# ScalarE normalises the rows that are transposed, VectorE forms only their shift, and the merge order is set anew

## The chip, the cores and the metric

The kernel runs on one core of a Trainium2 chip. The metric is the device time of one execution in microseconds (us), the median of several runs. Engines are named as the profile names them: PE is TensorE's matmul, PEld its weight load, DVE is VectorE, ACT is ScalarE, POOL is GpSimd, SP is SyncE, which here only issues transfers.

## The reference

The input x is 16 batches of 512 rows of 128 numbers, float32. Six sublayers follow each other; each reads a layer norm of x and adds to x:

```python
def _layernorm(x, axis=-1, eps=1e-05):
    m = jnp.mean(x, axis=axis, keepdims=True)
    v = jnp.var(x, axis=axis, keepdims=True)
    return (x - m) / jnp.sqrt(v + eps)

x = L0_attn_x
x = x + 0.5 * _L0_ffn_ref(_layernorm(x), ...)     # gated experts: 8, top 2
x = x + _L0_attn_ref(_layernorm(x), ...)          # causal attention, one head of 128
x = x + 0.5 * _L0_ffn_ref(_layernorm(x), ...)
x = x + 0.5 * _L1_ffn_ref(_layernorm(x), ...)     # rmsnorm, 16 heads of 8 with rope, rmsnorm, 4 experts
x = x + _L1_attn_ref(_layernorm(x), ...)          # linear attention, no softmax
x = x + 0.5 * _L1_ffn_ref(_layernorm(x), ...)
```

`_L1_ffn_ref` holds two sublayers of its own: attention with 16 query heads on 4 key heads, behind an rmsnorm, and a mixture of 4 experts behind another rmsnorm.

## The kernel before

**Tiling.** One batch is a tile of 128 partitions by 4 blocks of 128 columns (T = 4 row blocks). Batches are worked on in two streams, s = 0 and 1, each with its own buffers and its own half of the eight PSUM banks. A batch passes through eight stages: ffn, attn0, ffn, pre, heads, moe, linear, pre, heads, moe. The stage pre makes queries and keys of the 16-head attention, heads is that attention (scores, maxima, exponentials, weighted sums), moe its output projection and the four experts.

**Order.** Every engine runs one fixed list of instructions in order. Each stage is a Python generator for each engine, cut into ticks by `yield`. The function `weave` merges the ticks of the two streams by a weight for each tick (`FFN_W`, `MOE_W`, `HEADS_W` and so on): it always takes the tick whose stream has walked the shorter distance. All engines merge by the same weights, so a weight decides on all five engines at once what stands before what. A loop of eight turns works off two batches a turn; in the profile a steady turn is 464 to 468 us. The streams are offset, so that while one is in heads the other is in ffn, attn0, linear or pre, and while one is in moe the other is in ffn, linear or pre.

**The front.** Each stage but heads starts with a function called front, 16 times in a turn. DVE takes statistics of the four row blocks (L1156, L1160), adds the constant (L1164, in pre L1166 too, in moe L1168 and L1169), and signals `sums_ready`. POOL raises to the power -1/2 (L1058, `roots`) and signals `rstd_ready`. DVE then normalises the four blocks, one instruction each: L1180 subtracts the mean and multiplies by the root, where there is a layer norm; L1183 only multiplies, in moe. The result is XN, or XR where it goes into an rmsnorm too. In pre both are formed: XR, which is transposed, and then XN, which moe adds much later. The last of the four signals `normed`. PE transposes the blocks (L577), ACT copies the result to xT (L883), and the first matmul of the stage reads xT. Three ticks hold this on every engine. PE fills them with matmuls on zeros (`keep_warm`, L592, as many as the table `WARM` says) so that its clock does not fall.

**Beside the front.** In heads DVE reduces each block of scores to its maxima (L1401, nmax); PE writes the scores of three or four units ahead (L783, L784), and waits for the reduction that empties a bank. In moe, ACT makes tanh and a copy of each unit (L944, L947), DVE multiplies (L1342), POOL multiplies again (L1089, 128 x 512 from two SBUF tiles), and PE does L733, L739 and L751.

The lines that signal and wait around the front:

```python
dve.wait_ge(rstd_ready[s].sem, rstd_ready[s].at(f, 1))    # DVE, ahead of L1180
pe.wait_ge(normed[s].sem, normed[s].at(f, 1))             # PE, ahead of L577
act.wait_ge(turned[s].sem, turned[s].at(f, 1))            # ACT, ahead of L883
```

## Time and profile before

| what | value |
|---|---|
| median of 3 runs | 3803.87 us (3802.83 to 3807.02) |
| the profiled execution | 3806.99 us, of which the span is 3805.1 us |
| granted TensorE clock, mean | 0.959 of full speed |
| busy, share of the span | PE 87%, DVE 68%, ACT 44%, POOL 33% |
| fronts | 128, of which 96 with a layer norm and 32 in moe |
| matmuls on zeros | 480 |

The profile times every instruction of one execution. A row of a group gives the line, the engine, the operation, what it writes and reads, the count, the busy time, the mean time of one instruction in ns, and the idle time of the engine just before it with who ended it. Rows of the timeline give a start in us from the span's start and a length; "x4" merges four instructions. Consecutive instructions of one engine overlap by about 0.1 us, so four normalisations of 0.34 us take 1.12 us.

### The profile page before, as it was taken

To read this page: it belongs to the slowest core of one execution; us is meant where nothing else is said; L and a number is where in the kernel's file an instruction comes from. 1 tells how busy PE (TensorE), PEld (TensorE's weight loads), DVE (VectorE), ACT (ScalarE), POOL (GpSimd) and SP (SyncE) were. 2 spreads that over 40 slices of the span, in tenths; PEclk is the share of its full clock that TensorE was granted. 3 is DMA by queue.
4 is the path that set the end of the run, shared out by engine and by line. 5 is a ranking of instruction groups with operands and counts; after the bars stand their busy time and mean duration, and the time that the engine had idled before them with its cause. 6 is when DMAs were issued, how large, how long until landed. Compare 5 with 4: busy or idle time off the path is not lost.

```text
span 3805.1 us, 72572 instructions
## 1 busy us (share of the span) xinstructions
PE 3319.7 (87%) x21293; PEld 1989.2 (52%) x21508; DVE 2606.3 (68%) x7331; ACT 1670.3 (44%) x3059; POOL 1268.6 (33%) x2337
## 2 busy tenths in 40 slices
PE   6788898889898998989989899897988979889897
PEld 4454555455554555545555455554555545555454
DVE  4676766757677576775767757777667675677764
ACT  2436344354443543445435444354443444434534
POOL 4224332343223432234322343233422334233333
PEclk8899999999999999999999999999999999999998
DMA  2110100101101011020110201101001010010110
GB/s 58 23 24 21 23 7 21 42 2 24 27 2 43 2 24 26 2 43 2 24 26 3 43 1 24 26 7 38 6 19 27 19 26 12 13 23 20 21 23 4
DMA packets 62097, 78.06 MB, mean 21 GB/s; under 512 B 8264, under 2 KB 55888, under 8 KB 60048
## 3 DMA queue, kind: packets, MB, share of 16 engines
q1 hardware_dynamic: 59760, 71.55, 8.8%
q8 instruction: 186, 3.05, 0.3%
q14 instruction: 231, 1.89, 0.2%
q10 hardware_dynamic: 1920, 1.57, 0.1%
HBM read 9.13 MB, written 4.19 MB: 4 GB/s over the span
## 4 chain that ended last, share of the span: by engine, by line
PE 61%; DVE 21%; issue 8%; POOL 4%; ACT 4%; DMA 1%; ACTq 1%; DVEq 1%; POOLq 0%; SPq 0%
PE bank L739 8%; PE bank L835 7%; PE bank L733 7%; DVE nmax L1401 6%; PE bank L751 6%; PE bank L821 5%; PE bank L619 5%; PE bank L629 5%; PE bank L783 3%; PE bank L577 3%; DVE stats L1156 2%; PE bank L784 2%; DVE work L1342 1%; POOL roots L1058 1%; ACT work L988 1%
## 5 line engine op out<-in xcount | busy, mean ns | idle before, releaser
L1401 DVE TENSOR_REDUCE nmax<-bank 128x1 f32<-128x512 f32 (+3 forms) x1408 | 841.5, 636 | 242.3 <-PE bank L784 228.7
L988 ACT ACTIVATE work<-bank 128x512 f32<-128x512 f32 x1280 | 727.1, 601 | 491.1 <-PE bank L821 363.1
L1124 POOL TENSOR_SCALAR_AFFINE_SELECT work<-work 128x256 f32<-128x256 f32 (+1 forms) x1280 | 468.9, 370 | 1032.5 <-ACT work L988 1018.9
L1089 POOL TENSOR_TENSOR work<-work 128x512 f32<-128x512 f32 x384 | 513.3, 1340 | 673.3 <-DVE work L1342 528.1
L821 PE MATMUL bank<-Qs,Ks 128*128 128x256 bf16 (+3 forms) x1928 | 429.6, 300 | 97.9 <-DVE nmax L1401 85.5
L1342 DVE SCALAR_TENSOR_TENSOR work<-work,bank 128x512 f32<-128x512 f32 x384 | 262.7, 684 | 320.9 <-PE bank L739 302.0
L751 PEld LDWEIGHTS bank<-w,work 128*128 128x128 f32 x3072 | 391.3, 191 | 152.4 <-issue 126.8
L783 PE MATMUL bank<-Ks,Qs 128*128 128x128 bf16 (+2 forms) x1536 | 389.5, 287 | 89.4 <-DVE nmax L1401 62.6
L733 PE MATMUL bank<-xT,w 128*128 128x512 f32 x768 | 414.6, 622 | 17.8 <-ACT work L947 14.8
L944 ACT ACTIVATE work<-bank 128x512 f32<-128x512 f32 x384 | 228.4, 595 | 448.2 <-PE bank L733 447.7
L739 PE MATMUL bank<-xT,w 128*128 128x512 f32 x768 | 405.3, 610 | 22.2 <-DVE work L1342 22.1
L751 PE MATMUL bank<-w,work 128*128 128x128 f32 x3072 | 404.6, 276 | 12.8 <-POOL work L1089 11.5
L835 PE MATMUL bank<-work,Vp 128*32 128x512 f32 (+3 forms) x4096 | 362.5, 449 | 31.2 <-POOL work L1124 31.2
L784 PE MATMUL bank<-Kd,Qs 128*128 128x128 bf16 x2048 | 360.6, 226 | 5.9 <-DVE nmax L1401 5.1
L1058 POOL TENSOR_TENSOR roots<-sums,minus_half 128x4 f32<-128x4 f32 (+1 forms) x128 | 149.4, 1167 | 546.1 <-DVE sums L1169 230.8
L892 ACT ACTIVATE work<-bank,b 128x512 f32<-128x512 f32 x256 | 176.0, 688 | 313.7 <-PE bank L619 311.1
L783 PEld LDWEIGHTS bank<-Ks,Qs 128*128 128x128 bf16 x1536 | 154.2, 102 | 289.1 <-DVE nmax L1401 115.8
L629 PEld LDWEIGHTS bank<-W,work 128*128 128x128 f32 x2048 | 261.9, 193 | 79.4 <-issue 58.0
L821 PEld LDWEIGHTS bank<-Qs,Ks 128*128 128x128 bf16 x2048 | 165.3, 98 | 260.3 <-DVE nmax L1401 134.4
L1241 DVE SCALAR_TENSOR_TENSOR X<-bank,wroute,X 128x128 f32<-128x128 f32 x960 | 266.8, 342 | 29.5 <-PE bank L629 20.1
L619 PE MATMUL bank<-xT,W 128*128 128x512 f32 x512 | 282.7, 636 | 0.4
L629 PE MATMUL bank<-W,work 128*128 128x128 f32 x2048 | 277.5, 279 | 5.3 <-DVE X L1241 3.7
(161 smaller groups left out, 4134.6 us busy)
## 6 DMA issues: line engine op xcount, KB each, us to landing
Qs<-Qs SPq DMA_DIRECT2D x64, 288.0 KB
Qs<-q_part SPq DMA_DIRECT2D x96, 128.0 KB
Ks<-k_part SPq DMA_DIRECT2D x288, 32.0 KB
Kd<-Ks SPq DMA_DIRECT2D x32, 216.0 KB
Qs<-Qs SPq DMA_DIRECT2D x64, 96.0 KB
Xin<-in_x SPq DMA_DIRECT2D x16, 256.0 KB, 5.5
out_x<-X SPq DMA_DIRECT2D x16, 256.0 KB, 2.3
w<-in_w SPq DMA_DIRECT2D x3, 768.0 KB, 6.2
```

The lines of the kernel that those rows point to most:

```text
L619: mm(bank[:, S0[s] + e % 2, :], W1[:, e, :], x, start=True, stop=True).then_inc(z_ready[s].sem, 1)
L629: i = mm(bank[:, (Y1, Y0)[d % 2][s], t * P:(t + 1) * P], hT[s][:, d % 2, t * P:(t + 1) * P], W2[:, d, :], start=True, stop=True)
L733: mm(bank[:, S0[s], :], w13[:, 0, e, c * P:(c + 1) * P], x, start=True, stop=True)\
L739: mm(bank[:, S1[s], :], w13[:, 1, e, c * P:(c + 1) * P], x, start=True, stop=True)\
L751: i = mm(bank[:, (Y1, Y0)[e % 2][s], t * P:(t + 1) * P], gT[s][:, u % GR, t * P:(t + 1) * P], w2[:, e, c, :], start=(c == 0 and t == 0), s ...
L783: mm(bank[:, b, c * w:c * w + t * P], q, Ks[s][:, g, 0:t * P], start=True, stop=True)
L821: i = mm(bank[:, b, col:col + (T - q0) * P], Ks[s][:, g, kt * P:(kt + 1) * P], Qs[s][:, g * REP + j, q0 * P:], start=True, stop=True)
L835: i = mm(bank[32 * j:32 * j + 32, AV[s], q0 * P:], Vp[s][:, kt, g, :], E[s][:, (g * TU + u) % RING, col:col + (T - q0) * P], start=(kt == ...
L988: A(E[s][:, m % RING, :], bank[:, ring_bank(("t", (g, u)), s), :], ACT.Exp, scale=float(HD) ** -0.5).then_inc(e_ready[s].sem, 1)
L1089: G.tensor_tensor(gT[s][:, u % GR, :], upT[s][:, u % 2, :], h1T[s][:, u % 2, :], ALU.mult)\
L1124: G.affine_select(out=v, in_=v, compare_op=ALU.is_ge, fill=0.0, base=0, pattern=pat, channel_multiplier=-1).then_inc(e_masked[s].sem, 1)
L1401: V_.tensor_reduce(nmax[s][:, g % 2, heads[0]:heads[0] + c, t], src, AX_X, ALU.max, negate=True).then_inc(mx_used[s].sem, 1)
```

## The change

ACT's front gets the normalisation in its second tick: four activations that read the rows and write XR or XN, with the root as scale and, where there is a layer norm, a shift as bias (function Identity; Copy in moe). The shift is minus mean times root; DVE forms it after `rstd_ready` in one instruction of 128 x 4 or, in pre, 128 x 8, into a new tile `centre`, and signals `centre_ready`, for which ACT waits. In moe ACT waits for POOL's `rstd_ready` itself. The XN of pre, which is not transposed, stays on DVE and moves one tick later. Some weights of FFN_W, MOE_W and HEADS_W are other numbers, and `WARM` asks for more matmuls on zeros: one more in each ffn, linear and pre, and four in place of one ahead of heads, two of them behind another wait (`q_stacked`).

```diff
-    FFN_W = [3.5, 3.82, 3] + [1.38] * 8 + [1.49, 0.49, 2.49, 1.38, 1.38, 0.65, 1.38, 1.1, 1.38, 1.79, 3.19, 2.08]
+    FFN_W = [3.5, 3.82, 3] + [1.38] * 8 + [1.07, 0.91, 2.49, 0.98, 1.38, 0.23, 1.8, 1.1, 1.38, 2.19, 3.19, 2.08]
...
-    HEADS_W = [19.5] + [0.78] * 11 + [1.3] * 54
+    HEADS_W = [19.5, 0.23] + [0.78] * 10 + [1.85] + [1.3] * 53
...
-    WARM = dict(ffn=(0, 4, 2), attn0=(2, 0, 0), linear=(4, 3, 1), moe=(0, 0, 0), pre=(1, 2, 0), out=(0,), heads=(1, 0))
+    WARM = dict(ffn=(1, 4, 2), attn0=(2, 0, 0), linear=(5, 3, 1), moe=(0, 0, 0), pre=(1, 3, 0), out=(0,), heads=(2, 2))
...
+        centre = pair("centre", [P, 2, T])
...
-            def front(f, s):
-                yield
+            def front(f, s, src, layer, root):
+                yield
+                dst, kind = (XR if root else XN)[s], 1 if root else 0
+                if layer:
+                    act.wait_ge(centre_ready[s].sem, centre_ready[s].at(layer_front(f), 1))
+                else:
+                    act.wait_ge(rstd_ready[s].sem, rstd_ready[s].at(f, 1))
+                for t in range(T):
+                    if layer:
+                        i = A(dst[:, t, :], src[:, t, :], ACT.Identity, bias=centre[s][:, kind, t:t + 1],
+                              scale=roots[s][:, kind, t:t + 1])
+                    else:
+                        i = A(dst[:, t, :], src[:, t, :], ACT.Copy, scale=roots[s][:, kind, t:t + 1])
+                i.then_inc(normed[s].sem, 1)
                 yield
                 act.wait_ge(turned[s].sem, turned[s].at(f, 1))
...
                 i.then_inc(sums_ready[s].sem, 1)
                 yield
-                dve.wait_ge(rstd_ready[s].sem, rstd_ready[s].at(f, 1))
-                for k, dst in ((1, XR), (0, XN)):
...
+                if layer:
+                    dve.wait_ge(rstd_ready[s].sem, rstd_ready[s].at(f, 1))
+                    kinds = slice(0, 2 if root else 1)
+                    V_.scalar_tensor_tensor(out=centre[s][:, kinds, :], in0=roots[s][:, kinds, :], scalar=-1.0,
+                                            in1=mean.unsqueeze(1).to_broadcast([P, 2 if root else 1, T]),
+                                            op0=ALU.mult, op1=ALU.mult).then_inc(centre_ready[s].sem, 1)
+                yield
+                if layer and root:
                     for t in range(T):
...
+                        i = V_.tensor_scalar(XN[s][:, t, :], src[:, t, :], mean[:, t:t + 1], roots[s][:, 0, t:t + 1],
+                                             ALU.subtract, ALU.mult)
+                    own(i)
                 yield
```

What the weights and the code move is seen in the lists of the engines. In the rows below the number behind a name is the stream; the new kernel's line numbers are some higher (L783 is L789, L1401 is L1415, L944 is L962, L883 is L901).

TensorE, where stream 0 starts heads (Ks, Kd, Qs) and stream 1 its ffn (xT, Wg) in the first turn; before:

```order
L783 MATMUL bank<-Ks_0,Qs_0 128x128
L784 MATMUL bank<-Kd_0,Qs_0 128x128
L592 MATMUL bank<-zeros,identb 128x512 x2
L577 MATMUL bank<-ident,XN_1 128x128 x4
L783 MATMUL bank<-Ks_0,Qs_0 128x128
L784 MATMUL bank<-Kd_0,Qs_0 128x128
L783 MATMUL bank<-Ks_0,Qs_0 128x128
L784 MATMUL bank<-Kd_0,Qs_0 128x128 x5
L613 MATMUL bank<-Wg,xT_1 128x8 x4
```

The same place in the changed kernel:

```order
L789 MATMUL bank<-Ks_0,Qs_0 128x128
L790 MATMUL bank<-Kd_0,Qs_0 128x128
L789 MATMUL bank<-Ks_0,Qs_0 128x128
L790 MATMUL bank<-Kd_0,Qs_0 128x128
L598 MATMUL bank<-zeros,identb 128x512 x2
L583 MATMUL bank<-ident,XN_1 128x128 x4
L790 MATMUL bank<-Kd_0,Qs_0 128x128 x4
L789 MATMUL bank<-Ks_0,Qs_0 128x384
L790 MATMUL bank<-Kd_0,Qs_0 128x128
L619 MATMUL bank<-Wg,xT_1 128x8 x4
```

A score unit of this part is two pairs of L783 and L784, and the last unit of a key head is four of L784. Before, nine of the eleven units of the first key head stood ahead of the transposes of XN_1; now ten stand there, and only the last one is behind.

VectorE at the same place, from the statistics of the ffn front on; before:

```order
L1156 BN_STATS stats_1<-Xin_1 128x6 x4
L1160 BN_AGGR mv_1<-stats_1 128x2 x4
L1164 TENSOR_SCALAR sums_1<-mv_1 128x4
L1401 TENSOR_REDUCE nmax_0<-bank 128x1 x5
L1180 TENSOR_SCALAR XN_1<-Xin_1,mv_1,roots_1 128x128 x4
L1401 TENSOR_REDUCE nmax_0<-bank 128x1 x3
L1401 TENSOR_REDUCE nmax_0<-bank 128x2 x2
L1401 TENSOR_REDUCE nmax_0<-bank 128x4
```

The same place in the changed kernel:

```order
L1174 BN_STATS stats_1<-Xin_1 128x6 x4
L1178 BN_AGGR mv_1<-stats_1 128x2 x4
L1182 TENSOR_SCALAR sums_1<-mv_1 128x4
L1415 TENSOR_REDUCE nmax_0<-bank 128x1 x6
L1194 SCALAR_TENSOR_TENSOR centre_1<-roots_1,mv_1 128x4
L1415 TENSOR_REDUCE nmax_0<-bank 128x1 x2
L1415 TENSOR_REDUCE nmax_0<-bank 128x2 x2
L1415 TENSOR_REDUCE nmax_0<-bank 128x4
```

The four normalisations have gone, and in their place stands the one small instruction that forms the shift, behind six reductions of heads and not five.

ScalarE, where stream 1 is in moe (work_1) and stream 0 starts pre (xT_0), in the first turn; before:

```order
L944 ACTIVATE work_1<-bank 128x512
L947 ACTIVATE work_1<-bank 128x512
L944 ACTIVATE work_1<-bank 128x512
L947 ACTIVATE work_1<-bank 128x512
L883 ACTIVATE xT_0<-bank 128x512
L944 ACTIVATE work_1<-bank 128x512
L947 ACTIVATE work_1<-bank 128x512
```

The same place in the changed kernel:

```order
L962 ACTIVATE work_1<-bank 128x512
L965 ACTIVATE work_1<-bank 128x512
L894 ACTIVATE XR_0<-X_0,centre_0,roots_0 128x128 x4
L962 ACTIVATE work_1<-bank 128x512
L965 ACTIVATE work_1<-bank 128x512
L901 ACTIVATE xT_0<-bank 128x512
L962 ACTIVATE work_1<-bank 128x512
L965 ACTIVATE work_1<-bank 128x512
```

The four activations that write XR_0 stand ahead of a pair of moe's activations of the other stream, and the copy to xT_0 stands behind that pair.

## Rows read from the trace of the kernel before

**Rows 1.** Page, part 1: busy us (share of the span) and instruction count of each engine.

```profile
PE 3319.7 (87%) x21293; PEld 1989.2 (52%) x21508; DVE 2606.3 (68%) x7331; ACT 1670.3 (44%) x3059; POOL 1268.6 (33%) x2337
```

**Rows 2.** Page, part 4: shares of the chain that ended last, by engine.

```profile
PE 61%; DVE 21%; issue 8%; POOL 4%; ACT 4%; DMA 1%; ACTq 1%; DVEq 1%; POOLq 0%; SPq 0%
```

**Rows 3.** Windows, two turns: length, busy (count) PE PEld DVE ACT POOL, PEclk, DMA, GB/s.

```profile
1507.96:1975.13 467.17, 412.96 (x2661) 247.07 (x2688) 324.93 (x916) 208.39 (x382) 154.20 (x288) 0.96 0.09 20
...
2442.78:2906.44 463.66, 407.45 (x2661) 243.77 (x2688) 324.89 (x916) 208.48 (x382) 154.19 (x288) 0.98 0.09 20
```

**Rows 4.** Groups by line and form: what, count | busy us, mean ns | idle before.

```profile
L1180 DVE TENSOR_SCALAR XN<-X,mv,roots 128x128 f32<-128x128 f32 x320 | 92.1, 348 | 37.7 <-POOL roots L1058 37.7
...
L1180 DVE TENSOR_SCALAR XR<-X,mv,roots 128x128 f32<-128x128 f32 x128 | 62.3, 546 | 6.2 <-POOL roots L1058 5.4
...
L1183 DVE TENSOR_SCALAR XR<-Y,roots 128x128 f32<-128x128 f32 x128 | 27.8, 281 | 3.3 <-POOL roots L1058 3.1
...
L1169 DVE SCALAR_TENSOR_TENSOR sums<-rsq,mv 128x4 f32<-128x4 f32 x32 | 5.2, 162 | 1.1
...
L1204 DVE TENSOR_TENSOR tie<-tie,rank 128x16 f32<-128x16 f32 x64 | 44.7, 699 | 2.2
...
L925 ACT ACTIVATE gram<-bank 128x128 f32<-128x128 f32 x16 | 4.4, 278 | 17.0 <-PE bank L691 17.0
...
L944 ACT ACTIVATE work<-bank 128x512 f32<-128x512 f32 x384 | 228.4, 595 | 448.2 <-PE bank L733 447.7
...
L892 ACT ACTIVATE work<-bank,b 128x512 f32<-128x512 f32 x256 | 176.0, 688 | 313.7 <-PE bank L619 311.1 <-PE bank L629 1.8
...
L957 ACT ACTIVATE q_part<-work 128x512 bf16<-128x512 f32 x32 | 20.2, 631 | 5.5 <-DVE work L1364 5.5
...
L592 PE MATMUL bank<-zeros,identb 128*128 128x512 bf16 x385 | 124.5, 424 | 27.5 <-issue 19.2 <-DVE identb L1151 4.2 <-ACT C L877 2.7
```

**Rows 5.** Windows of 5 us, around a front of linear and a front of pre.

```profile
1645.00:1650.00 5.00, 2.99 (x24) 1.48 (x23) 4.83 (x18) 0.00 (x0) 1.01 (x1) 1.00 0.12 26
...
1660.00:1665.00 5.00, 2.52 (x11) 1.75 (x12) 4.45 (x13) 1.32 (x3) 1.89 (x2) 0.64 0.00 0
```

**Rows 6.** Timeline, a front of linear beside heads: start us, us, engine, line, what.

```profile
1647.55 0.28 PE L783 MATMUL bank<-Ks,Qs 128*128 128x256 bf16 x1 [1.58 <-DVE nmax L1401]
...
1649.67 1.11 DVE L1180 TENSOR_SCALAR XN<-X,mv,roots 128x128 f32<-128x128 f32 x4
...
1650.69 1.48 DVE L1401 TENSOR_REDUCE nmax<-bank 128x1 f32<-128x384 f32 x3
...
1650.83 0.66 PE L577 MATMUL bank<-ident,XN 128*128 128x128 f32 x4 [0.41 <-DVE XN L1180]
```

**Rows 7.** Timeline, a front of pre beside moe, the same turn.

```profile
1615.36 2.50 POOL L1089 TENSOR_TENSOR work<-work 128x512 f32<-128x512 f32 x2
...
1616.08 2.37 DVE L1180 TENSOR_SCALAR XR<-X,mv,roots 128x128 f32<-128x128 f32 x4
...
1617.66 0.60 ACT L944 ACTIVATE work<-bank 128x512 f32<-128x512 f32 x1 [3.11 <-PE bank L733]
...
1619.20 0.60 ACT L883 ACTIVATE xT<-bank 128x512 f32<-128x512 f32 x1 [0.45 <-PE bank L577]
...
1619.89 0.65 PE L761 MATMUL bank<-xT,mproj 128*128 128x512 f32 x1
```

**Rows 8.** Timeline, first and last of the turn's 16 fronts.

```profile
1514.45 1.12 DVE L1180 TENSOR_SCALAR XN<-Xin,mv,roots 128x128 f32<-128x128 f32 x4 [1.19 <-POOL roots L1058]
...
1515.62 0.66 PE L577 MATMUL bank<-ident,XN 128*128 128x128 f32 x4 [1.27 <-DVE XN L1180]
...
1947.02 2.06 DVE L1180 TENSOR_SCALAR XR<-X,mv,roots 128x128 f32<-128x128 f32 x4
...
1949.13 0.66 PE L577 MATMUL bank<-ident,XR 128*128 128x128 f32 x4 [0.63 <-DVE XR L1180]
```

**Rows 9.** Timeline, the projection behind the front of pre in rows 5.

```profile
1664.67 2.07 PE L761 MATMUL bank<-xT,mproj 128*128 128x512 f32 x2
```

More of the change, by code:

```diff
@@ L108, in macaron_kernel @@
     FRONT_W = [3.5, 3.82, 3]
-    FFN_W = [3.5, 3.82, 3] + [1.38] * 8 + [1.49, 0.49, 2.49, 1.38, 1.38, 0.65, 1.38, 1.1, 1.38, 1.79, 3.19, 2.08]
+    FFN_W = [3.5, 3.82, 3] + [1.38] * 8 + [1.07, 0.91, 2.49, 0.98, 1.38, 0.23, 1.8, 1.1, 1.38, 2.19, 3.19, 2.08]
     ATTN0_W = [3.5, 3.82, 3, 3.4, 3.31, 0.8, 1.39, 3.31, 5.82, 5.23]
-    MOE_W = [3.96, 3.1, 3.78, 4.13, 3.24, 2.99, 0.83, 1.3, 1.77] + [1.3] * 4 + [0.47, 2.13] + [1.3] * 6 + [0.8, 1.3, 0.55, 2.55] + [1.3] * 5 + [0.44, 2.16, 1.3, 1.3]
+    MOE_W = [3.96, 3.1, 3.78, 4.13, 3.24, 2.99, 0.83, 1.3, 1.77] + [1.3] * 4 + [0.47, 2.13] + [1.3] * 6 + [0.8, 1.3, 0.55, 2.55, 1.3, 1.3, 0.54, 2.06, 1.3, 0.44, 2.16, 1.3, 1.3]
     LINEAR_W = [3.5, 3.82, 2.76, 1.32, 0.73, 1.7, 2.27]
@@ L329, in macaron_kernel @@
         rstd_ready = rises("rstd_ready")
+        centre_ready = rises("centre_ready")
         normed = rises("normed")
@@ L420, in macaron_kernel, with layer_front @@
         ]
+        def layer_front(f):
+            return Nth(f.turn, 6, f.first // 8 * 6 + (0, 1, 2, 3, None, 4, 5)[f.first % 8])
         def idle(ticks):
@@ L886, in ffn @@
             def ffn(n, f, s, batch):
-                yield from front(f, s)
+                yield from front(f, s, X[s] if batch is None else Xin[s], True, False)
                 for e in range(NE0):
@@ L903, in attn0 @@
             def attn0(n, f, s):
-                yield from front(f, s)
+                yield from front(f, s, X[s], True, False)
                 act.wait_ge(qkv_ready[s].sem, qkv_ready[s].at(n, 1))
@@ L921, in linear @@
             def linear(n, f, s):
-                yield from front(f, s)
+                yield from front(f, s, X[s], True, False)
                 for k, (dst, b) in enumerate(((gram, S0), (gramC, S1), (mix, S0))):
@@ L933, in moe @@
                 yield
-                yield from front(f, s)
+                yield from front(f, s, Y[s], False, True)
                 yield
@@ L952, in pre @@
             def pre(n, f, s):
-                yield from front(f, s)
+                yield from front(f, s, X[s], True, True)
                 yield
@@ L1172, in front @@
                 yield
-                dve.wait_ge(rstd_ready[s].sem, rstd_ready[s].at(f, 1))
-                for k, dst in ((1, XR), (0, XN)):
-                    if not (layer, root)[k]:
-                        continue
-                    for t in range(T):
-                        scale = roots[s][:, k, t:t + 1]
-                        if layer:
-                            i = V_.tensor_scalar(dst[s][:, t, :], src[:, t, :], mv[s][:, t, 0:1], scale,
-                                                 ALU.subtract, ALU.mult)
-                        else:
-                            i = V_.tensor_scalar(dst[s][:, t, :], src[:, t, :], scale, None, ALU.mult)
-                    if k or not root:
-                        i.then_inc(normed[s].sem, 1)
-                    else:
-                        own(i)
-                yield
+                if layer:
[6 more added lines that the diff above has]
+                if layer and root:
+                    for t in range(T):
+                        i = V_.tensor_scalar(XN[s][:, t, :], src[:, t, :], mean[:, t:t + 1], roots[s][:, 0, t:t + 1],
+                                             ALU.subtract, ALU.mult)
+                    own(i)
                 yield
```

## The prediction

> **What bounds the kernel now.** I read the busy shares first. PE is busy for 87% of the span, DVE for 68%, ACT for 44% [rows 1]. The chain that ended last lies on PE for 61% and on DVE for 21%, on ACT for 4% [rows 2]. So PE sets the time, in places DVE does, and ACT has room on average.
>
> Then the windows by turn. The turn from 1507.96 takes 467.17 us, that from 2442.78 takes 463.66 us, with the same counts and DVE busy 324.9 us in both; the granted clock is 0.96 in the one and 0.98 in the other [rows 3]. So PE is unoccupied for 54 us of a turn, and two hundredths of clock go with 3.5 us.
>
> Then the timeline at each of the 16 fronts of the turn from 1508 on. In ten the transposes start 0.05 to 0.06 us after the last normalisation ends (first: XN at 1514.45 for 1.12 us, transposes at 1515.62; last: XR at 1947.02 for 2.06 us, transposes at 1949.13 [rows 8]), in one more 0.2 and in one 0.3 us after it. In the other four there are 0.9 to 2.0 us of room. So the length of a normalisation is nearly everywhere what PE's next step hangs on.
>
> What PE loses by it differs. Beside the score part of heads DVE is the limit: from 1645 to 1650 it is busy 4.83 us of 5 and PE only 2.99 [rows 5]; PE waits 1.58 us there for a reduction that stands behind the statistics, and the next reductions wait from 1649.67 to 1650.69 behind the normalisation [rows 6]. Beside moe PE is the limit, and DVE has gaps.
>
> **The change part by part.**
>
> *ACT's four instructions.* No row shows this form. A copy of 128 columns takes 0.278 us; a source in SBUF and not in a bank adds 0.036 (0.631 against 0.595); a bias from a tile adds 0.093 (0.688 against 0.595) [rows 4]. The scale from a tile adds nothing at the least and as much as the bias at the most: 0.41 to 0.50 us. Four with 0.1 us of overlap, as DVE's four have, are 1.33 to 1.70 us. I take 1.70, since the bias is the nearest row. In moe, without the bias, I take 1.33 by the same step, with 0.95 as the lower end. The Trainium skill, ScalarE: Activation LUTs, section What ACT_TABLE_LOAD costs, has 93 ns for each pointer operand, the scale among them; the trace agrees for the bias, and by the page four are 1.64 us.
>
> *The shift.* A like instruction of 128 x 4 takes 0.16 us [rows 4], the handover 0.05 (the end of XN at 1650.78, transposes at 1650.83 [rows 6]). So an ordinary front has 0.16 + 0.05 + 1.70 = 1.91 us in place of 1.12: 0.8 us later. In moe, which needs no shift, it is 1.33 in place of four of 0.281 with overlap, 0.86 [rows 4]: 0.45 later.
>
> *The shift beside GpSimd.* XR takes 0.546 us on the mean where XN takes 0.348, and 2.37 us for four where POOL runs L1089 [rows 4, 7]. This looks as if a removed stall were a gain. But the shift too reads two tiles of SBUF, and L1204, which does, takes 0.699 us on the mean for 16 columns [rows 4]. I price it with the same stall, 2.37 - 1.12 = 1.25 us: it ends at 1617.5, ACT's four at 1619.2, XR ended at 1618.45. And in ACT's list a pair of moe stands between them and the copy to xT; the first of that pair ran at 1617.66 [rows 7]. It now starts behind them, and the copy at 1620.2 in place of 1619.20; so L761 moves from 1619.89 to about 1620.9: 1.0 us later. The Trainium skill, SBUF — State Buffer, section SBUF: two separate sides, says that a VectorE instruction with two SBUF inputs and a GpSimd instruction shut each other out for their whole length. By it the stall stays, as costed; without it these three fronts would be 1.25 us shorter each, 30 us over the run.
>
> *DVE's relief.* Four normalisations hold DVE for 1.02 us (1649.67 to 1650.69 [rows 6]); with the shift's 0.16 in their place 0.86 us is given back. The XN of pre stays.
>
> *The sum of a turn.* Five fronts lie beside the score part (the one of rows 6, the pre front of rows 5, the first of rows 8, two more like them). DVE's relief counts there in full at most, nothing at least: 4.3 us gained, and I take it in full since DVE is busy nearly throughout. Against it PE waits for the transposes 0.8 us longer at the turn's start and in the pre front, where the wait was on them alone, less the 0.4 us of one more score unit that now stands ahead at the first: 1.2 us lost. Together 3.1 gained.
>
> Beside moe or late in heads six fronts have no room: three of pre at 1.0, one of ffn at 0.8, two of moe at 0.45 and 0.3: 4.55 lost; the reductions and L1342 that come sooner give back some 0.4, so 4.1. Four fronts have 0.9 to 2.0 us of room and lose nothing. The sixteenth, a linear front right behind moe's, starts its statistics 0.86 us sooner, since four XR have left DVE, and comes out even.
>
> *Matmuls on zeros.* 22 more in a turn. One takes 124.5 / 385 = 0.32 us on the mean of both clocks [rows 4]. At heads' start they lie in the 1.58 us that PE waits for DVE anyway [rows 6], in the fronts in the longer waits. Two or so lie where PE has work: 0.6 us lost.
>
> *The clock.* Behind the thin stretches PE runs for a part of the time at the lower of its two levels, 1.2 in place of 2.4 GHz: 0.64 granted from 1660 to 1665 [rows 5], and L761 takes 2.07 us for two [rows 9], where one takes 0.65 at the full clock [rows 7], so about 0.8 us is lost on it. The added matmuls fill the gaps that came before such stretches, while ACT's length widens others. Bounds: the 3.5 us of rows 3, gained or lost. I take it as gained, since 12 of the 22 stand ahead of heads, where the widest waits are.
>
> The sum: -3.1 + 4.1 + 0.6 - 3.5 = -1.9 us a turn, 15 us in eight turns. The profiled execution took 3806.99 us; it becomes 3792. The median lies 3.1 us lower, so I predict 3789 us.
>
> **The rivals.**
>
> *The clock does not rise.* Then the sum is +1.6 us a turn, 13 in all: 3817 us. For it speaks that PE's gap ahead of the transposes grows by 0.4 to 0.8 us in just the fronts behind which the clock is low now; against it, that the zeros go into them.
>
> *ScalarE's chain sets the end, slower.* POOL, DVE and ACT now stand behind each other, and PE is one list: while it waits for the transposes, it feeds DVE no scores, and DVE's relief turns into waiting. Then the five fronts cost 5 x 0.8 less 3 x 0.4 = 2.8 in place of the gain of 3.1. With 4.1, 0.6 and no clock term that is 7.5 us a turn: 3864 us. It decides as soon as PE's wait at the transposes beside heads is longer than 0.86 us more than now. For it: the gap of 1.27 us at 1515.62 [rows 8]; against it: 4.83 of 5 us on DVE [rows 5]. The Trainium skill has it as a rule, ScalarE: Activation LUTs, section Rules for kernel authors: multiply and add belong on VectorE. The trace agrees as far as the single step goes, 0.35 against 0.5 us.
>
> *The scale is free and the merge hides the rest, faster.* With 1.33 in place of 1.70 us eleven fronts gain 0.37 us, 4.1 us a turn: 3756 us.
>
> *Relief and delay cancel.* Then it stays within 0.2% (8 us, what a measurement of this kernel can tell from no change).
>
> **How the numbers follow.** The forecast has 0.30, most of it faster, a quarter within 0.2%. The faster rival has 0.24, the clock 0.21 (slower, a little of it within 0.2%), cancelling 0.12, ScalarE's chain 0.13. Faster: 0.22 + 0.24 + 0.04 for the better half of the rest = 0.50. Same: 0.18. Slower: 0.32. The forecast's own range is 3775 to 3803. Eight in ten reach from just under the faster rival, 3750, to between the two slower ones, 3832.
>
> **What would show it.** In the profile after, ACT's four take 1.7 us and ACT is busier by about 96 x 1.7 + 32 x 1.33 = 206 us, DVE less by some 96 x 1.02 + 32 x 0.86 - 96 x 0.16 = 110 us, and by up to 40 more where stalls go; the shift means 0.16 us beside heads and over 0.5 beside L1089. PE's wait for nmax falls by 20 to 35 us, that for XN and XR grows by 30 to 60 us. The mean clock is at 0.97 or above. Wrong would be: a clock at or under 0.96, waits for nmax that have not fallen, or a time above 3832 us, where PE's list is blocked at the transposes.

## The result, and the profile after it

The changed kernel is slower: 3844.15 us (median of 4 runs, 3839.85 to 3849.77) against 3805.44 us for the kernel before on the same chip, a ratio of 1.0101 (95% interval 1.008 to 1.0121). The forecast was 3789 us in a range of 3750 to 3832, so it had the wrong sign and the range missed. The profiled execution took 3849.77 us, its span is 3847.8 us, its granted clock 0.958 where it was 0.959.

Engines, and then the chain that ended last, of the changed kernel (they answer to [rows 1, 2]):

```profile
PE 3361.1 (87%) x21469; PEld 2006.3 (52%) x21684; DVE 2512.9 (65%) x6915; ACT 1856.8 (48%) x3571; POOL 1267.7 (33%) x2337
...
PE 63%; DVE 18%; issue 8%; ACT 7%; POOL 3%; ACTq 1%; DVEq 0%; POOLq 0%; DMA 0%; SPq 0%
```

The work did move: ACT is busy for 186 us more and DVE for 93 us less. The chain gained on ACT (4 to 7%) what DVE gave up (21 to 18%). Two turns, as in [rows 3]:

```profile
1523.73:1998.29 474.56, 420.33 (x2683) 250.72 (x2710) 312.72 (x864) 231.69 (x446) 153.78 (x288) 0.96 0.09 19
...
2471.64:2943.73 472.09, 416.76 (x2683) 248.36 (x2710) 312.60 (x864) 231.69 (x446) 154.15 (x288) 0.97 0.09 20
```

These two turns take 7 to 8 us more; over the whole span it is 42.7 / 8 = 5.3 us a turn. PE is still unoccupied for 54 to 55 us of a turn, though 22 more matmuls on zeros lie in its gaps. In e2 below, which has the old zeros, it is 58 to 59 us in two like turns. So the gaps grew, and the zeros turned the growth into busy time. The groups (count | busy us, mean ns | idle before), as in [rows 4], and below them three of the kernel before:

```profile
L894 ACT ACTIVATE XN<-X,centre,roots 128x128 f32<-128x128 f32 x192 | 78.8, 482 | 96.6 <-DVE centre L1194 95.7
L894 ACT ACTIVATE XR<-X,centre,roots 128x128 f32<-128x128 f32 x128 | 52.7, 482 | 82.0 <-DVE centre L1194 82.0
L897 ACT ACTIVATE XR<-Y,roots 128x128 f32<-128x128 f32 x128 | 40.7, 390 | 54.0 <-POOL roots L1076 54.0
L1194 DVE SCALAR_TENSOR_TENSOR centre<-roots,mv 128x8 f32<-128x8 f32 x32 | 18.4, 575 | 5.4 <-POOL roots L1076 5.4
L1194 DVE SCALAR_TENSOR_TENSOR centre<-roots,mv 128x4 f32<-128x4 f32 x64 | 12.7, 199 | 40.5 <-POOL roots L1076 40.5
L1200 DVE TENSOR_SCALAR XN<-X,mv,roots 128x128 f32<-128x128 f32 x128 | 59.1, 522 | 0.0
L583 PE MATMUL bank<-ident,XN 128*128 128x128 f32 x256 | 46.7, 311 | 43.6 <-ACT XN L894 43.6
L583 PE MATMUL bank<-ident,XR 128*128 128x128 f32 x256 | 46.0, 309 | 59.9 <-ACT XR L894 35.2 <-ACT XR L897 24.7
L598 PE MATMUL bank<-zeros,identb 128*128 128x512 bf16 x561 | 168.0, 416 | 32.6 <-issue 18.6 <-DVE identb L1169 4.2 <-DMA Qs<-q_part 4.0
L1415 DVE TENSOR_REDUCE nmax<-bank 128x1 f32<-128x512 f32 (+3 forms) x1408 | 845.5, 637 | 308.8 <-PE bank L790 293.8 <-DVE X L1265 1.1
```

```profile
L1401 DVE TENSOR_REDUCE nmax<-bank 128x1 f32<-128x512 f32 (+3 forms) x1408 | 841.5, 636 | 242.3 <-PE bank L784 228.7
L577 PE MATMUL bank<-ident,XN 128*128 128x128 f32 x256 | 49.5, 325 | 40.8 <-DVE XN L1180 40.3
L577 PE MATMUL bank<-ident,XR 128*128 128x128 f32 x256 | 45.3, 304 | 47.7 <-DVE XR L1180 26.0 <-DVE XR L1183 21.1
```

One activation with scale and bias takes 482 ns, with the scale alone 390 ns, where DVE took 348 and 281. DVE stood idle ahead of its reductions for 228.7 us before because a bank was not yet written; now for 293.8. That is 65 of the 93 us by which DVE was relieved. PE stood idle at the transposes for 40.8 + 47.7 = 88.5 us before and for 43.6 + 59.9 = 103.5 us now.

A front of pre beside moe (start, length), to be laid beside [rows 7]:

```profile
1635.23 2.50 POOL L1107 TENSOR_TENSOR work<-work 128x512 f32<-128x512 f32 x2
...
1635.96 0.56 DVE L1194 SCALAR_TENSOR_TENSOR centre<-roots,mv 128x8 f32<-128x8 f32 x1
...
1636.44 2.13 DVE L1200 TENSOR_SCALAR XN<-X,mv,roots 128x128 f32<-128x128 f32 x4
1636.56 1.65 ACT L894 ACTIVATE XR<-X,centre,roots 128x128 f32<-128x128 f32 x4 [1.84 <-DVE centre L1194]
1638.11 0.58 ACT L962 ACTIVATE work<-bank 128x512 f32<-128x512 f32 x1
...
1638.59 0.58 ACT L965 ACTIVATE work<-bank 128x512 f32<-128x512 f32 x1
...
1639.07 0.58 ACT L901 ACTIVATE xT<-bank 128x512 f32<-128x512 f32 x1
...
1639.74 1.09 PE L767 MATMUL bank<-xT,mproj 128*128 128x512 f32 x2
```

The shift is stalled beside L1107, as forecast, though less: 0.56 us, not 1.41. It ends at 1636.52, about when the first of POOL's two ends (1635.23 + 1.34), and XN, which follows it, takes 2.13 us for four. The copy to xT stands 3.84 us behind the start of the pair of L1107, before 3.84 too (1615.36 to 1619.20). So this stream loses nothing here, where 1.0 us was counted. The pair L962 and L965 between them belongs to moe, the other stream; it starts 0.58 us later than before (2.88 us behind L1107's start, 2.30 before).

### The profile page after: what moved, and what is told of

It reads as the page before. It is cut to its first block, busy times and chain, and to the rows that moved or that the text cites. A ratio compares the mean times of both kernels' runs of the same rounds, so it can differ in the third digit from the quotient of the medians.

```text
span 3847.8 us, 73060 instructions
## 1 busy us (share of the span) xinstructions
PE 3361.1 (87%) x21469; PEld 2006.3 (52%) x21684; DVE 2512.9 (65%) x6915; ACT 1856.8 (48%) x3571; POOL 1267.7 (33%) x2337
## 4 chain that ended last, share of the span: by engine, by line
PE 63%; DVE 18%; issue 8%; ACT 7%; POOL 3%; ACTq 1%; DVEq 0%; POOLq 0%; DMA 0%; SPq 0%
PE bank L745 7%; PE bank L739 7%; PE bank L841 7%; PE bank L757 6%; PE bank L625 6%; PE bank L635 5%; PE bank L827 5%; DVE nmax L1415 5%; PE bank L583 3%; PE bank L789 3%; DVE stats L1174 2%; ACT XN L894 2%; PE bank L790 2%; ACT work L1006 1%; DVE work L1356 1%
## 5 line engine op out<-in xcount | busy, mean ns | idle before, releaser
L1415 DVE TENSOR_REDUCE nmax<-bank 128x1 f32<-128x512 f32 (+3 forms) x1408 | 845.5, 637 | 308.8 <-PE bank L790 293.8
L1107 POOL TENSOR_TENSOR work<-work 128x512 f32<-128x512 f32 x384 | 513.4, 1340 | 679.8 <-DVE work L1356 540.4
L827 PE MATMUL bank<-Qs,Ks 128*128 128x256 bf16 (+3 forms) x1928 | 436.4, 303 | 88.1 <-DVE nmax L1415 83.3
L789 PE MATMUL bank<-Ks,Qs 128*128 128x128 bf16 (+2 forms) x1536 | 387.7, 286 | 81.8 <-DVE nmax L1415 60.2
L962 ACT ACTIVATE work<-bank 128x512 f32<-128x512 f32 x384 | 228.5, 595 | 399.2 <-PE bank L739 397.8
L790 PE MATMUL bank<-Kd,Qs 128*128 128x128 bf16 x2048 | 359.1, 225 | 6.1 <-DVE nmax L1415 5.7
L789 PEld LDWEIGHTS bank<-Ks,Qs 128*128 128x128 bf16 x1536 | 153.5, 102 | 282.3 <-DVE nmax L1415 112.3
L827 PEld LDWEIGHTS bank<-Qs,Ks 128*128 128x128 bf16 x2048 | 166.3, 99 | 250.4 <-DVE nmax L1415 129.6
```

The lines of the kernel that those rows point to most:

```text
L789: mm(bank[:, b, c * w:c * w + t * P], q, Ks[s][:, g, 0:t * P], start=True, stop=True)
L827: i = mm(bank[:, b, col:col + (T - q0) * P], Ks[s][:, g, kt * P:(kt + 1) * P], Qs[s][:, g * REP + j, q0 * P:], start=True, stop=True)
L1107: G.tensor_tensor(gT[s][:, u % GR, :], upT[s][:, u % 2, :], h1T[s][:, u % 2, :], ALU.mult)\
L1415: V_.tensor_reduce(nmax[s][:, g % 2, heads[0]:heads[0] + c, t], src, AX_X, ALU.max, negate=True).then_inc(mx_used[s].sem, 1)
```

## The experiments

The us column is (ratio - 1) x 3807, the clock that of the profiled execution. e5 and e12 leave the normalisation out: ScalarE only copies the rows with a fixed scale, so they show what a short front costs and are no kernels to use.

| kernel | median us | ratio, 95% interval | us | clock |
|---|---|---|---|---|
| the changed kernel | 3844.15 | 1.0101 (1.008 to 1.0121) | +38 | 0.958 |
| e1: changed, old zeros | 3839.34 | 1.0077 (1.0062 to 1.0092) | +29 | 0.956 |
| e2: the move of the normalisation alone | 3849.24 | 1.0105 (1.0086 to 1.0125) | +40 | 0.955 |
| e3: before, new zeros | 3797.7 | 0.9966 (0.9952 to 0.9979) | -13 | 0.969 |
| e4: before, new weights | 3816.18 | 1.0014 (1.0005 to 1.0024) | +5 | 0.955 |
| e5: e2 with one short activation | 3762.3 | 0.9884 (0.9869 to 0.9898) | -44 | 0.962 |
| e6: e2 with VectorE's load kept | 3862.8 | 1.0155 (1.0142 to 1.0168) | +59 | 0.953 |
| e7: moe's fronts alone | 3829.94 | 1.005 (1.0034 to 1.0066) | +19 | 0.95 |
| e8: pre's fronts alone | 3834.73 | 1.0077 (1.0064 to 1.009) | +29 | 0.955 |
| e9: the other fronts alone | 3844.91 | 1.0096 (1.0081 to 1.0112) | +37 | 0.95 |
| e10: two blocks on each engine | 3790.24 | 0.9956 (0.9943 to 0.9969) | -17 | 0.963 |
| e11: e10, new zeros | 3786.71 | 0.9949 (0.9933 to 0.9966) | -19 | 0.968 |
| e12: e5, new zeros | 3753.84 | 0.9855 (0.9839 to 0.987) | -55 | 0.971 |
| e13: three blocks on ScalarE | 3813.98 | 1.0025 (1.0014 to 1.0037) | +9 | 0.957 |
| e14: one block on ScalarE | 3793.43 | 0.9969 (0.9959 to 0.9979) | -12 | 0.964 |
| e15: changed, two blocks on each | 3788.49 | 0.9957 (0.9942 to 0.9972) | -16 | 0.965 |
| e16: e7, new zeros | 3821.03 | 1.0041 (1.0027 to 1.0055) | +16 | 0.962 |

### Which part of the change costs

Three theories stood: S, ScalarE's longer chain; Z, the added zeros; M, the new order. e1 takes the zeros of the changed kernel back (the first line below), e2 takes FFN_W, MOE_W and HEADS_W back too, so that only the move of the normalisation is left. e3 is the first line the other way, in the kernel before; e4 puts the three tables of weights into the kernel before (the second line is the first of them).

```diff
-    WARM = dict(ffn=(1, 4, 2), attn0=(2, 0, 0), linear=(5, 3, 1), moe=(0, 0, 0), pre=(1, 3, 0), out=(0,), heads=(2, 2))
+    WARM = dict(ffn=(0, 4, 2), attn0=(2, 0, 0), linear=(4, 3, 1), moe=(0, 0, 0), pre=(1, 2, 0), out=(0,), heads=(1, 0))
...
-    FFN_W = [3.5, 3.82, 3] + [1.38] * 8 + [1.49, 0.49, 2.49, 1.38, 1.38, 0.65, 1.38, 1.1, 1.38, 1.79, 3.19, 2.08]
+    FFN_W = [3.5, 3.82, 3] + [1.38] * 8 + [1.07, 0.91, 2.49, 0.98, 1.38, 0.23, 1.8, 1.1, 1.38, 2.19, 3.19, 2.08]
```

> The changed kernel with the table of matmuls on zeros of the kernel before (480 in place of 656). PE was busy 41 us longer after the change and idle as long as before (487 us against 485), and the matmuls on zeros alone take 168.0 in place of 124.5 us. Theory Z, the added zeros are the loss: they lie in PE's path, so the time falls by about 42 us to 3803 us, PE idle stays at 487 us. Theory S, ScalarE's longer chain is the loss and the zeros only fill the waits it makes: the time stays at 3840 us or more, PE idle grows by what the zeros filled, some 40 us, and the granted clock falls or stays.

> The move of the normalisation alone: old merge weights and old zeros. Theory Z: near the kernel before, 3795 to 3812 us, since relief of VectorE and ScalarE's delay cancel. Theory S: 3835 us or more. A third, M, that the new merge order costs by itself: then this is clearly faster than the run with only the old zeros.

> The kernel before with only the new table of matmuls on zeros (656). Theory Z: 176 more at 0.24 us are 42 us, 3847 us. Theory S: the zeros go into waits that are there anyway, 3805 to 3815 us.

> The kernel before with only the new merge weights. Theories Z and S: within 5 us of before, 3800 to 3811 us, since few instructions change places. Theory M, the order is the loss: 3820 us or more.

The move alone costs 40 us, all of the loss; the new weights give 11 of it back (by the two intervals, give or take 9), the zeros take 9 again (give or take 10, so this may be nothing). So Z and M fell. On the kernel before, the same zeros gain 13 us, give or take 5.

The linear front of [rows 6] in e2, where the order is that of before (its sums stand 23.08 us later in the trace, 1669.77 against 1646.69), and then three rows of before around those of rows 6:

```profile
1669.77 0.17 DVE L1182 TENSOR_SCALAR sums<-mv 128x4 f32<-128x4 f32 x1
...
1672.75 0.15 DVE L1194 SCALAR_TENSOR_TENSOR centre<-roots,mv 128x4 f32<-128x4 f32 x1
1672.82 2.08 DVE L1415 TENSOR_REDUCE nmax<-bank 128x1 f32<-128x384 f32 x4
1672.93 1.65 ACT L894 ACTIVATE XN<-X,centre,roots 128x128 f32<-128x128 f32 x4 [8.98 <-DVE centre L1194]
...
1674.63 0.66 PE L583 MATMUL bank<-ident,XN 128*128 128x128 f32 x4 [1.14 <-ACT XN L894]
...
1675.55 1.29 DVE L1415 TENSOR_REDUCE nmax<-bank 128x2 f32<-128x512 f32 x2 [0.65 <-PE bank L790]
...
1676.76 0.68 DVE L1303 TENSOR_TENSOR X<-X,XN 128x512 f32<-128x512 f32 x1
...
1677.79 1.29 DVE L1415 TENSOR_REDUCE nmax<-bank 128x1 f32<-128x512 f32 x2 [0.36 <-PE bank L790]
```

```profile
1646.69 0.17 DVE L1164 TENSOR_SCALAR sums<-mv 128x4 f32<-128x4 f32 x1
...
1653.88 0.68 DVE L1289 TENSOR_TENSOR X<-X,XN 128x512 f32<-128x512 f32 x1
...
1654.68 1.89 DVE L1401 TENSOR_REDUCE nmax<-bank 128x1 f32<-128x512 f32 x3
```

The reductions start 0.95 us sooner than before (1672.82 - 23.08 = 1649.74, before 1650.69). Then DVE stands idle for 0.65 us, since the matmuls that fill its next bank stand in PE's list behind the transposes, and these wait for ACT. Of the 0.95 us, 0.20 are left at the addition (1676.76 - 23.08 = 1653.68, before 1653.88), and the reductions that began at 1654.68 begin at 1654.71 now, while the transposes come 0.72 us later (1674.63 - 23.08 = 1651.55, before 1650.83). The relief has become waiting; DVE gains nothing by this front, and loses nothing either.

The loss lies elsewhere. The copies to xT (L883, here L901) mark the 16 fronts of a turn. Over four turns, e2 loses 4.8 us a turn against the kernel before, and 3.4 of them lie between the pre front whose copy stands at 1812.75 in the kernel before and the next one at 1949.83, with an ffn, an attn0, an ffn and a moe front between (2.7, 2.7, 4.0 and 4.1 us in the four turns). The last of these fronts, a pre beside moe, in e2 (it answers to the last two of [rows 8]):

```profile
1972.60 1.09 DVE L1194 SCALAR_TENSOR_TENSOR centre<-roots,mv 128x8 f32<-128x8 f32 x1
...
1973.73 1.65 ACT L894 ACTIVATE XR<-X,centre,roots 128x128 f32<-128x128 f32 x4 [0.83 <-DVE centre L1194]
...
1975.43 0.66 PE L583 MATMUL bank<-ident,XR 128*128 128x128 f32 x4 [1.27 <-ACT XR L894]
```

Here the shift is stalled for most of its 1.09 us, the transposes start 2.83 us behind its start (before 2.11 behind that of XR), and PE waits 1.27 us for them in place of 0.63. From the copy of the moe front ahead to this one it is 26.5 us in e2 and 25.4 before, in each of the four turns.

### Length, or ScalarE's list; and what the relief is worth

All five are e2 with one edit. e5, on ScalarE:

```diff
-                for t in range(T):
-                    if layer:
-                        i = A(dst[:, t, :], src[:, t, :], ACT.Identity, bias=centre[s][:, kind, t:t + 1],
-                              scale=roots[s][:, kind, t:t + 1])
-                    else:
-                        i = A(dst[:, t, :], src[:, t, :], ACT.Copy, scale=roots[s][:, kind, t:t + 1])
+                i = A(dst[:, :, :], src[:, :, :], ACT.Copy, scale=0.05)
```

e6, on VectorE behind the shift (in moe behind a wait for `rstd_ready`, and without the mean):

```diff
+                for t in range(T):
+                    if layer:
+                        i = V_.tensor_scalar(spare[s][:, t, :], src[:, t, :], mean[:, t:t + 1],
+                                             roots[s][:, 1 if root else 0, t:t + 1], ALU.subtract, ALU.mult)
...
```

e7 takes the new branch of the front, on both engines, for moe alone, and the old one elsewhere; e8 has `if layer and root:` (pre) and e9 `if layer and not root:` (ffn, attn0, linear) in its place:

```diff
+                if not layer:
```

> The move of the normalisation alone (old zeros, old weights), but ScalarE writes XN or XR with one Copy of 128 x 512 and a fixed scale of 0.05 in place of the four exact ones (the rows are not normalised). All waits, the shift, the order of every list and VectorE's relief stay. One instruction should take 0.63 us where four take 1.64, so a front is 0.16 + 0.05 + 0.63 = 0.84 us in place of 1.12 before. Theory L, the length of ScalarE's four is the loss: the 43 us of the move alone go and some 2 us a turn more, at most 3800 us, and faster than before by 5 to 35 us. Theory Q, the loss is the place in ScalarE's list (what stands behind the waiting front, and the front behind the other stream's work): it stays at 3830 or above. Between them would be both.

> The move alone again, but VectorE also makes the four normalisations as before, behind the shift, into a tile that nobody reads. So ScalarE's chain is as in the move alone, and VectorE has its old load. The difference to the move alone (3849) is what VectorE's relief is worth. If the relief turns wholly into waiting, 3849 to 3856. If it is cashed as the prediction had it, 4.3 us a turn, it is 35 us more: 3884. Behind the shift the four also delay the next reductions as before, so a value between says how much of the 0.86 us of a front is cashed.

> Old zeros and weights; only moe's 32 fronts are normalised on ScalarE (Copy with the root as scale), the 96 with a layer norm on VectorE as before. By length alone a front is 4 instructions of 0.39 in place of 0.28, less overlap: 0.4 us later, and without room in 2 of 4 fronts a turn: 16 x 0.4 = 6 us, 3815. If what counts is that the activations stand in ScalarE's list, up to the prediction's 0.45 for all 32 and the wait of the other stream's work behind them: 3825. Under 3808 would say that moe's part is the good part of the change.

> Old zeros and weights; only pre's 32 fronts have the shift and XR on ScalarE. By the prediction 3 of 4 a turn lie beside moe at 1.0 us each, the fourth beside heads at 0.8 or gained: 24 us, 3832. If only the length counts where PE has nothing else, 16 x 0.8 = 13 us, 3821. If the parts add up, e7's and e8's differences to before leave, of the 41 us of the whole move, what the 64 fronts of ffn, attn0 and linear cost.

> Old zeros and weights; the 64 fronts of ffn, attn0 and linear have the shift and XN on ScalarE, pre's and moe's stay on VectorE. Moe's part alone cost 19 us (3830) and pre's alone 28 (3835), the whole move 43 (3849). If the parts add up, this one is worth -4 us: 3803. If instead each us of length costs about 0.64 us (the short activations: 1.01 us a front less in 96 fronts and 0.7 less in 32 moved the time by 87 us) and the relief is small, it is 64 x 0.8 x 0.64 = 33 less 7 for the relief: 3833, and the parts overlap because all of them also lower the clock.

e5 decides for the length (theory L): with every wait and every place as in e2, the time falls by 84 us, to 44 under the kernel before. It does not normalise, so all numbers behind its fronts are others; the splits below, which do, show the same. Its activation, and the engines of e2 and of e6, of which DVE is to be compared (215 matmul records that the trace of e6 has are missing from that of e2, see below):

```profile
L892 ACT ACTIVATE XN<-X 128x512 f32<-128x512 f32 x48 | 30.1, 627 | 106.7 <-DVE centre L1189 106.5
```

```profile
PE 3333.5 (87%) x21293; PEld 1995.6 (52%) x21508; DVE 2509.3 (65%) x6915; ACT 1855.7 (48%) x3571; POOL 1265.9 (33%) x2337
```

```profile
PE 3366.8 (87%) x21508; PEld 2000.6 (52%) x21508; DVE 2634.4 (68%) x7427; ACT 1855.1 (48%) x3571; POOL 1265.9 (33%) x2337
```

A front of e5 is 1.65 - 0.63 = 1.02 us shorter than in e2 (0.7 in moe): 96 x 1.02 + 32 x 0.7 = 120 us for 84, or 0.70 us of time for each us of length. e6 puts 125 us of work back on DVE (2634.4 - 2509.3, which is 28 us more than DVE had before, since the shift stays) and costs 19 us: 15% of this load reaches the time. The two prices fit each other: a front of e5 is 96 x 0.28 + 32 x 0.23 = 34 us shorter than before over the run, and 0.70 x 34 + 19 = 43 us is what e5 gains, 44.

The parts did not add up: 19 + 29 + 37 = 85 us against 40. e9 came out at 37, above the 26 (33 less 7 for the relief) that proportion to the length asked for, and far from the -4 of adding up.

### Splitting the front

e10 is e2 with the edit below: on ScalarE the first loop, on VectorE, behind the shift, the second (in moe without the mean). e13 has `(0, 1, 2)` and `(3,)`, e14 has `(0,)` and `(1, 2, 3)`.

```diff
-        normed = rises("normed")
+        normed = rises("normed", 2)
...
-                pe.wait_ge(normed[s].sem, normed[s].at(f, 1))
+                pe.wait_ge(normed[s].sem, normed[s].at(f, 2))
...
-                for t in range(T):
+                for t in (0, 1):
...
+                for t in (2, 3):
+                    if layer:
+                        i = V_.tensor_scalar((XR if root else XN)[s][:, t, :], src[:, t, :], mean[:, t:t + 1],
+                                             roots[s][:, 1 if root else 0, t:t + 1], ALU.subtract, ALU.mult)
...
+                i.then_inc(normed[s].sem, 1)
```

> Old zeros and weights; each front is split: VectorE forms the shift and normalises blocks 2 and 3, ScalarE blocks 0 and 1 at the same time. A front is 0.16 + 0.05 + 0.86 = 1.07 us on ScalarE and 0.16 + 0.58 = 0.74 on VectorE, in place of 1.12 before; in moe 0.78 against 0.86. VectorE is relieved by some 0.4 us a front. By length and relief (full relief was worth 13.6 us): 7 + 128 x 0.05 x 0.64 = 11 us faster than before, 3796. If the split costs two handovers more than it saves, or the order on ScalarE counts: 3810 or more.

> Old zeros and weights; ScalarE normalises blocks 0 to 2, VectorE block 3. A front is 0.16 + 0.05 + 1.27 = 1.48 us on ScalarE in place of 1.12 before (in moe 1.13 in place of 0.86). In proportion to length: (96 x 0.36 + 32 x 0.27) x 0.64 = 28 us lost, 10 gained by three quarters of the relief: 3826. If the loss comes by a threshold (only ScalarE's full length uncovers the gaps): under 3808.

> Old zeros and weights; ScalarE normalises block 0, VectorE blocks 1 to 3. A front is 0.16 + 0.86 = 1.02 us on VectorE, in place of 1.12 (in moe 0.61 in place of 0.86). In proportion: (96 x 0.10 + 32 x 0.25) x 0.64 = 11 us and 3 for the relief: 3794. By a threshold at the old length it is within 5 us of the split in halves as well, so this run only bounds the short side: the halves should not be beaten by more than 3 us.

The linear front in e10:

```profile
1640.15 0.17 DVE L1182 TENSOR_SCALAR sums<-mv 128x4 f32<-128x4 f32 x1
...
1643.12 0.15 DVE L1194 SCALAR_TENSOR_TENSOR centre<-roots,mv 128x4 f32<-128x4 f32 x1
1643.19 0.60 DVE L1201 TENSOR_SCALAR XN<-X,mv,roots 128x128 f32<-128x128 f32 x2
...
1643.31 0.88 ACT L894 ACTIVATE XN<-X,centre,roots 128x128 f32<-128x128 f32 x2 [8.99 <-DVE centre L1194]
...
1643.70 3.40 DVE L1424 TENSOR_REDUCE nmax<-bank 128x1 f32<-128x384 f32 x6
...
1644.24 1.12 PE L583 MATMUL bank<-ident,XN 128*128 128x128 f32 x4
```

The transposes start 1.12 us behind the start of the shift (before 1.16 behind that of XN; they take 1.12 us and not 0.66, as the granted clock is 0.50 from 1644 to 1646 here and was at full speed at this front before), and DVE makes its six reductions in one go as before, but 0.45 us sooner (counted from the sums: 1643.70 - 1640.15 against 1650.69 - 1646.69). With 4, 3, 2 and 1 blocks on ACT the difference to before is +40, +9, -17 and -12 us. From two blocks to three and from three to four a front grows by 0.39 us (0.29 in moe), 46 us in all, for 26 and 31 us, and a quarter of the relief (5 us) has to be added to each: 0.66 and 0.77 us for each us. No threshold shows. From two to one the length is VectorE's own, and nothing more is won.

### The zeros and the clock

Four more with the changed kernel's `WARM`: e11 is e10 with it, e12 is e5, e16 is e7, and e15 is the changed kernel, weights and zeros, with the split of e10.

```diff
-    WARM = dict(ffn=(0, 4, 2), attn0=(2, 0, 0), linear=(4, 3, 1), moe=(0, 0, 0), pre=(1, 2, 0), out=(0,), heads=(1, 0))
+    WARM = dict(ffn=(1, 4, 2), attn0=(2, 0, 0), linear=(5, 3, 1), moe=(0, 0, 0), pre=(1, 3, 0), out=(0,), heads=(2, 2))
```

> The split with the changed kernel's counts of matmuls on zeros. On the kernel before these gave 10 us (3798) and raised the clock from 0.958 to 0.970; on the changed kernel they cost 5 us. If they pay wherever the fronts are no longer than before, 3786 and a clock of 0.97; if they pay only where ScalarE is out of the chain, 3796 or more.

> The one short activation a front (a Copy of 128 x 512 with a fixed scale of 0.05, so the rows are not normalised) with the changed kernel's counts of matmuls on zeros. If the zeros fail to raise the clock in the changed kernel because ScalarE's length widens the gaps in which PE stands idle, they work here as they did on the kernel before: 10 us less than 3762, 3752, and a clock of 0.97. If the cause is another (the place of the transposes or the added matmuls in PE's list), the clock stays at 0.962 and the time at 3762 or above.

> The changed kernel with its new weights and zeros, but each front split in halves as in the split kernels. If its weights help wherever ScalarE has a part in the front (they gave back 10 us of the move's 43), this is under the split with new zeros, 3787: 3777 to 3782. If they only mend the long front, 3787 to 3795 (on the kernel before they cost 5 us).

> Only moe's 32 fronts on ScalarE, old weights, with the changed kernel's zeros. If moe's part cost its 19 us by the clock alone (its trace shows 4.2 us a turn more at the lower clock and 3.6 us less idle), the zeros take them away: 3798, as on the kernel before, with a clock of 0.97. If it is the length, it is 19 us above that: 3817.

The zeros gain 13 us on the kernel before and 11 on the short front; 3 on the split and 3 on moe's part, which the intervals do not tell from nothing; on the changed kernel they cost 9, give or take 10. The granted clock goes from 0.959 to 0.969, from 0.962 to 0.971, and from 0.963 to 0.968 where the front is no longer than before; on the changed kernel from 0.956 to 0.958. It also goes from 0.950 to 0.962 on moe's part, whose fronts are longer, and there the time hardly follows. One turn each of e3, e12, e7 and e16, in this order (length, PE, PEld, DVE, ACT, POOL, clock):

```profile
1515.49:1978.59 463.10, 409.72 (x2684) 244.93 (x2711) 324.92 (x917) 208.49 (x383) 153.92 (x288) 0.99 0.09 20
```

```profile
1494.72:1954.06 459.34, 411.28 (x2686) 246.61 (x2712) 311.95 (x865) 217.36 (x398) 153.81 (x288) 0.98 0.09 20
```

```profile
1523.95:1995.08 471.13, 420.56 (x2690) 250.98 (x2688) 321.87 (x901) 213.03 (x398) 153.62 (x288) 0.95 0.09 19
```

```profile
1524.87:1996.40 471.53, 419.16 (x2711) 249.07 (x2712) 321.90 (x901) 213.26 (x398) 153.61 (x288) 0.97 0.09 20
```

e16 came out at 3821, nearer to the 3817 of length than to the 3798 of the clock alone. In the turns shown the clock rose from 0.95 to 0.97 and the turn did not get shorter. But it stayed under the 0.99 of e3, so a part of moe's loss may still be clock that these zeros do not reach. The reason given ahead of e16 was in part a misreading, that of less idle time in e7. Its trace holds all 480 matmuls on zeros and all 2048 of L827, that of the kernel before 385 of the same 480 and 1928 of the same 2048 (L821). So its PE looks busier, and less idle, by work that was there before as well; the zeros alone are some 30 us (95 x 0.32):

```profile
L598 PE MATMUL bank<-zeros,identb 128*128 128x512 bf16 x480 | 161.8, 437 | 23.4 <-issue 16.5 <-DVE identb L1170 4.3 <-ACT C L883 2.7
```

PE's busy and idle time can be compared where the counts of its records are the same. So they are for before, e2 and e10, and for e3 and the changed kernel. The engines of e10 and of e3:

```profile
PE 3298.6 (87%) x21293; PEld 1976.9 (52%) x21508; DVE 2559.0 (68%) x7171; ACT 1768.0 (47%) x3315; POOL 1269.5 (34%) x2337
```

```profile
PE 3324.9 (88%) x21469; PEld 1984.0 (52%) x21684; DVE 2600.3 (68%) x7331; ACT 1671.0 (44%) x3059; POOL 1267.0 (33%) x2337
```

Against the kernel before, PE of e2 is idle for 28 us more and busy for 14 us more with the same matmuls (clock 0.959 to 0.955). PE of e10 is idle for 3 us more and busy for 21 us less (clock 0.963). And against e3, with the same zeros, the changed kernel has 14 us more of idle time and 36 us more of busy time (0.969 to 0.958). So in these traces much of what a front's length costs or gives back is not PE's wait itself: it comes as matmuls that run slower or faster. That the front's length moves the clock, and not the scatter of single runs, is not shown by one trace of each.

e15 shows that the new weights do not help a short front: 3788.5 against the 3786.7 of e11 is no difference. They gave 11 us back on the long one and cost 5 on the kernel before. e11 and e10 beat both kernels; they are 0.5 and 0.4% faster than the kernel before, and the intervals do not tell them apart.

## Why the prediction was wrong

**The forecast missed in three terms.** It said 1.9 us a turn gained, and it was 4.8 lost (38.5 / 8). By its terms:

| term, us a turn | predicted | measured | from |
|---|---|---|---|
| VectorE's relief | -4.3 | -2.4 | e6 less e2, 19 us |
| ScalarE's length | +1.2 + 4.1 | +7.4 | e2 and the relief, 40 + 19 us |
| new zeros, and the clock by them | +0.6 - 3.5 | +1.1 | the changed kernel less e1 (may be nothing) |
| new weights | not priced alone | -1.3 | e1 less e2 |

Of the 6.7 us between the two, the zeros and the clock are 4.0, the length 2.1 and the relief 1.9; the weights gave 1.3 back.

**The relief, in full at five fronts.** This step failed: 4.3 us a turn were counted at five fronts, and 2.4 came of all sixteen. DVE busy 4.83 of 5 us [rows 5] was read as: DVE is the limit, so each us off it is a us gained. But DVE and PE pass banks to each other in a loop, and the front lies on that loop: PE's list has the transposes ahead of the next scores. The relief can be cashed only up to the matmuls that stand ahead of them. This was the mechanism of the rival "ScalarE's chain sets the end", which was given 0.13, though its condition was not met in the linear front shown: PE's wait there grew from 0.41 to 1.14 us, by less than 0.86, and the relief still became waiting. Its price, 3864, was too high: it counted no relief, where 2.4 us a turn were cashed, and nothing for the weights.

**ScalarE's length.** The single step was right: 1.65 us for four where 1.70 was taken. The page ScalarE: Activation LUTs of the Trainium skill (section What ACT_TABLE_LOAD costs) has 93 ns for each pointer operand. The estimate by it was 1.64, and the trace agrees. In moe 390 ns each make some 1.3 us, as taken. Where it counts was wrong. Over the 16 fronts of a turn the added length is 12 x 0.8 + 4 x 0.45 = 11.4 us. The prediction let 5.3 of it through; 7.4 came through, 65%, as with every other length that was tried. The prices front by front were no guide: of the pre fronts beside moe, each priced at 1.0, the first one shown lost nothing and the last one of the turn lost 1.1 in e2.

**The shift beside GpSimd** was rightly seen to be stalled, 575 ns on the mean for 128 x 8 in pre against 199 for 128 x 4 elsewhere. But the stall was priced at 1.25 us for each of these fronts, and it took from little (0.56 us in all) to nearly that (1.09 us) in the two fronts shown, by how much of POOL's instruction was left.

**The zeros and the clock.** This step failed too, and by most: +1.1 us a turn, or nothing, where -2.9 was counted. Even on the kernel before, where the clock did rise, they give 13 / 8 = 1.6 us and not 2.9. The rival "the clock does not rise" (3817, given 0.21) was borne out in that term: PE waits 124 us at the transposes for XN and XR in e2 and, with the zeros in front of them, still 103.5 us in the changed kernel, where it waited 88.5 us before.

**What was to be seen.** ACT +186 us (206 forecast) and DVE -93 (110), as forecast. PE's wait for XN and XR, which was to grow by 30 to 60 us, grew by 15 (by 36 in e2, without the new zeros). PE's wait for nmax, which was to fall by 20 to 35 us, fell by 4 (153.2 to 149.2 over L827, L789 and L790), the clock stayed at 0.958, and the time is above 3832: the three signs named for a wrong forecast. The Trainium skill's rule that multiply and add belong on VectorE (ScalarE: Activation LUTs, Rules for kernel authors) speaks against the change, and e2 agrees, by 40 us; e10 does not, since half of the work on each engine is 17 us faster than all of it on VectorE.

**What stays open.** Why the parts cost 85 us alone and 40 together. Each part alone lowers the clock about as far as the whole (0.950 to 0.955), so some of it may be counted three times; how much, no run tells. Most of the loss is placed between two fronts of the turn, but how it splits over the five fronts there, and into wait and clock, is not shown.

## What to carry to other kernels

A busy engine in a stretch is not yet its limit: where it takes turns with another through a few banks, ask what the other's list has ahead of the next bank, and whether the moved work stands there. Work on such a handover is priced by its length first (here 0.7 us for each us) and by the load it takes off last (here 0.15). So split it over both engines rather than move it: the two halves side by side kept the length and still took load off, and here one block of four moved did as well as two (the intervals do not tell -12 from -17 us). And look at the clock of the stage behind: part of the cost of a longer handover came as slower matmuls.
